# Flamingo block on one core: the keys that two chunks share, as two products on half rows in place of three

## The chip, the cores and the metric

One core of a Trainium2 chip runs the whole kernel. The metric is device time in microseconds (us) of one execution; every time before the change comes from three runs, and every row from one further execution that was profiled.

## What is computed

A gated cross-attention block and a gated feed-forward block, in float32, on x of 2 x 2048 x 512, with a context of 77 keys per batch, 16 heads of 32, and a hidden width of 1536:

```python
x = x + tanh(g_xattn) * attention(layernorm(x), ctx, ctx)   # softmax(q k / sqrt(32), causal) v, then Wo
x = x + tanh(g_ffn)   * ffn(layernorm(x))                   # (silu(x Wg) * (x Wu)) Wd, weights int / 127
```

## The kernel before

A float32 operand of a product is kept as two fp32r rows, a rounded one ("high") and a remainder ("low"), and a product is the sum of three: high by high, low by high, high by low (`CROSS`). A high row is a copy by ACT with rounding (`t_high`, `m_high`, L760 and L775), a low row a subtraction by DVE (`t_low`, `m_low`, L1043 and L1055). Both read the bank in PSUM that PE filled.

**Attention** goes through 8 blocks of 512 queries; step n (1 to 7) computes scores, softmax and queries for block n and, beside it, the products with V and the output projection of block n-1. Block 0 has a code of its own (`first_block`), and the values and projection of block 7 follow the last step. A block has 4 tiles of 128 queries. In a tile there are 16 heads of 77 keys; 8 heads make a unit of 616 columns, 4 heads a group of 308. The weights of a tile, 128 queries by 1232 columns, are turned by PE in pieces of 128 x 128 (`transpose_p`, L1563), 10 a tile, in three parts r = 0, 1, 2 of 4, 4 and 2 pieces, called p(t, r). The parts take turns in two PSUM banks (`t_bank`). A part's chain is: PE turns (`t_full`), ACT rounds (`p_high`, `t_hi`), DVE subtracts (`p_low`, `t_free`). Pieces start at the columns `CS` of a unit; the third one (256 to 383) holds the last 52 keys of the unit's first group and the first 52 of its second.

`values` (L1603) makes one group's 32 x 4 rows of outputs for all 512 queries: 3 pieces by 3 products, 9 products of 128 x 512, in `m_bank[m % 2]`. It waits for `t_free` of the parts it reads, and by `m_wait` for the bank that the group two before used, which ACT rounds (`m_high` into aT) and DVE subtracts (`v_low`).

The order of the work is written out by hand for each engine; all of it is in-order. In `step`:

- PE (L1738): scores of tile 0; values 0 to 3; scores of tile 1; p(0,0), p(0,1); projection 0; p(0,2); projection 1; scores of tile 2; p(1,0) ... ; scores of tile 3; p(2,0), p(2,1); query 0; p(2,2); query 1; query 2; p(3,0); query 3; p(3,1); p(3,2). Query i+2 waits until query i's bank is free.
- ACT (L867): exponentials of a tile's second unit (`exp1(t)`, 8 instructions), then p(t-1, 2), the last part of the tile before; query 0 is rounded in the middle of `exp1` of tile 3.
- DVE (L1272): `denominator1(t)` waits for `exp1(t)`, then p(t-1, 2), statistics of a later block, `residual`, then `shift(t+1)`: the largest score of the next tile and the shifted scores that ACT's exponentials read. `shift0` is L1070 to L1079. After tile 3's shift come p(2,0), p(2,1), statistics, the remainder of query 0 (`q_low`), p(2,2), statistics, the remainder of query 1.

So p(0,2) stands on ACT and DVE between tile 1's exponentials and tile 2's largest score, p(1,2) between those of tiles 2 and 3, and p(3,2) stands on DVE ahead of the next step's first largest score.

V's rows reach their places (heads side by side, keys at the row of their piece, zeros elsewhere) by small DMAs on SP's queue, one per entry of `V_PLACES`, 12 per batch (L423). ACT then waits for all of a batch (`v_high`, L753), in the order of `first_block` before q(2) and p(3,0).

Of the kernel before, what the change touches and what calls it, by code (L numbers as in the profile page):

```python
# [5 lines left out]
def flamingo_gated_block(  # L6
# [45 lines left out]
    TB = TT * P  # L52
# [4 lines left out]
    GK = HG * SK  # L57
    UH = H // 2
    HK = UH * SK
    SH = 2 * (GK - 2 * P)  # L60
    CS = [0, P, 2 * P, 2 * P + SH, 3 * P + SH]
    CU = len(CS)
    NC = 2 * CU
    NV = 3 * G
    MH = HID // P
    EXACT = 2.0 ** 10
# [23 lines left out]
    def t_base(n):  # L90
        return 12 * n
# [9 lines left out]
    T_P2 = t_base(NB)  # L101
    M_LAST = m_base(NB)
# [4 lines left out]
    with ctx:  # L107
        def sb(name, shape, dt=f32, where=ctx):
            return where.enter_context(nc.sbuf_tensor(name, shape, dt))
# [50 lines left out]
        with ExitStack() as b1:  # L160
            e = sb("e", [P, 2, H, SK], f32, b1)
            V = sb("V", [P, B, 2, NV, P], f32r, b1)
# [27 lines left out]
            avg = sb("avg", [P, P], f32, c0)  # L190
        with ExitStack() as c1:
            pT = sb("pT", [P, 2, NC, TB], f32r, c1)
            xs = sb("xs", [P, KD, TB], f32, c1)
        with ExitStack() as c2:
            wide_raw = sb("wide_raw", [P, KD * 2 * HID], i32, c2)
# [21 lines left out]
        t_bank = [psum[:, 4, :], psum[:, 5, :]]  # L217
        m_bank = [psum[:, 6, :], psum[:, 7, :]]
# [77 lines left out]
        def v_places():  # L296

            places = []
            for odd in range(2):
                for c in range(3):  # L300
                    start = CS[2 * odd + c]
                    for j in range(HG):
                        first = (odd * HG + j) * SK
                        lo = max(first, start)
                        hi = min(first + SK, start + (SH if 2 * odd + c == 2 else P))
                        if lo < hi:
                            places.append((odd, c, j, lo - start, lo - first, hi - lo))
            return places

        V_PLACES = v_places()  # L310
        P_PARTS = ((0, 4), (4, 4), (8, 2))

        def too_wide(eng):

# [415 lines left out]
        def _(act):  # L730
# [26 lines left out]
            def wo_high(j):  # L757
                split_hi(wo_in, wo[:, 0, 2 * j:2 * j + 2], x_res[:, 2 * j:2 * j + 2, :])

            def t_high(i, slot, dst, parts=4):  # L760

                act.wait_ge(t_full, i + 1)
                src = t_bank[slot % 2][:, 0:parts * P].rearrange("p (c n) -> p c n", c=parts)
                nc.scalar.activation(dst, src, ACT.Copy).then_inc(t_hi, 1)  # L764

            def x_high_t(n, k):
# [2 lines left out]
                nc.scalar.activation(xT[:, 0, k, :], xs[:, k, :], ACT.Copy).then_inc(x_hi, 1)  # L769

            def p_high(n, t, r, at):
                first, parts = P_PARTS[r]
                t_high(t_base(n) + at, at, pT[:, 0, first:first + parts, t * P:(t + 1) * P], parts)

            def m_high(i, slot, dst):  # L775

# [252 lines left out]
        def _(dve):  # L1029
# [10 lines left out]
                dve.wait_ge(w_hi, i)  # L1040
                nc.vector.tensor_tensor(dst, src, hi.bitcast(f32), ALU.subtract).then_inc(w_split, 1)

            def t_low(i, slot, dst, hi, parts=4):  # L1043

                dve.wait_ge(t_hi, i + 1)
                src = t_bank[slot % 2][:, 0:parts * P].rearrange("p (c n) -> p c n", c=parts)
                nc.vector.tensor_tensor(dst, src, hi.bitcast(f32), ALU.subtract).then_inc(t_free, 1)  # L1047

            def p_low(n, t, r, at):
                c = slice(t * P, (t + 1) * P)  # L1050
                first, parts = P_PARTS[r]
                rr = slice(first, first + parts)
                t_low(t_base(n) + at, at, pT[:, 1, rr, c], pT[:, 0, rr, c], parts)

            def m_low(hi_count, slot, dst, hi):  # L1055

# [487 lines left out]
        def _(pe):  # L1544
            def product(dst, terms):

                for j, (stat, mov) in enumerate(terms):
                    last = nc.tensor.matmul(dst, stat, mov, start=(j == 0), stop=(j == len(terms) - 1))  # L1548
                return last
# [9 lines left out]
            def m_wait(i):  # L1559
                if not (isinstance(i, int) and i < 2):  # L1560
                    pe.wait_ge(m_free, i - 1)

            def transpose_p(n, t, r, at):  # L1563

                if r < 2:
                    pe.wait_ge((p0_ready, p1_ready)[r], 4 * n + t + 1)
                t_wait(t_base(n) + at)
                rows = e[:, t % 2].rearrange("p h k -> p (h k)")
                first, parts = P_PARTS[r]
                for j in range(parts):  # L1570
                    u, c = divmod(first + j, CU)
                    start = u * HK + CS[c]
                    last = nc.tensor.transpose(t_bank[at % 2][:, j * P:(j + 1) * P], rows[:, start:start + P],  # L1573
                                               ident[:, :])
                last.then_inc(t_full, 1)
# [26 lines left out]

            def values(i, m, b, split):  # L1603

                pe.wait_ge(t_free, split)
                m_wait(i)
                product(m_bank[m % 2][:, :],
                        [(V[:, B - 1 - b, a, 3 * m + c, :], pT[:, d, CU * (m // 2) + 2 * (m % 2) + c, :])
                         for c in range(3) for a, d in CROSS]
                        ).then_inc(m_full, 1)  # L1610

            def project(i, t):
                m_wait(i)
# [124 lines left out]
            def step(n, b, b_before, masked, more):  # L1738
                base = m_base(n)

                def p(t, r):
                    transpose_p(n, t, r, 3 * t + r)

                def o(t):
                    project(base + 4 + t, t)

                def q(m):
                    if more:
                        query(base + 8 + m, m)

                scores(n, 0, b, masked, (base - 2, base))
                for m in range(G):
                    values(base + m, m, b_before, t_base(n) - 2 + min(m, 2))
                scores(n, 1, b, False)
                p(0, 0)
                p(0, 1)
                pe.wait_ge(m_free, base + 4)
                pe.wait_ge(wo_split, 2)
                o(0)
                p(0, 2)  # L1760

# [24 lines left out]
                p(3, 0)  # L1786
                q(3)
                p(3, 1)
                p(3, 2)
# [7 lines left out]
                    step(n, b, b, False, True)  # L1797
            step(NB - 1, B - 1, B - 1, False, False)
            for m in range(G):
                values(M_LAST + m, m, B - 1, T_P2 - 2 + min(m, 2))  # L1800
                if m == 1:
                    turn(0, B22)
            turn(0, B21)
# [155 lines left out]
```

## Time and profile before

| | |
|---|---|
| median of 3 runs | 874.59 us (873.66 to 875.28) |
| the profiled execution: its own time | 874.07 us |
| its span, first to last instruction | 872.3 us |
| TensorE's granted clock, mean | 1.00 of 2.4 GHz |
| PE, DVE, ACT busy | 98%, 75%, 53% of the span |

The attention part ends at about 372 us of the span; the rest is the feed-forward part, which the change does not touch. Times in the rows are us from the span's start, then us of duration; an entry x8 merges eight instructions in a row; what stands in brackets is idle time before the instruction and what ended it. PEld is the load of a product's fixed operand, which runs beside the product before it.

### The profile page before, as it was taken

What the parts mean: (1) busy time and instruction counts of PE and PEld (TensorE: products, weight loads), DVE (VectorE), ACT (ScalarE), POOL (GpSimd) and SP (SyncE); (2) the same over time, 40 slices, a digit from 0 to 9 for tenths busy, and PEclk for the clock granted to TensorE, in tenths of its full rate; (3) what the DMA queues carried; (4) which work ended last, traced back from release to release, by engine and by line L of the source; (5) the groups of instructions that cost most, each with busy time, mean ns of one, the idle gap of its engine ahead of it and who ended that gap; (6) DMA issues with size and microseconds to landing.
All of it is one profiled execution on the core that took longest, in us unless ns stands there. A gap on an engine that the chain in (4) does not pass through costs nothing.

```text
span 872.3 us, 12869 instructions
## 1 busy us (share of the span) xinstructions
PE 855.0 (98%) x4087; PEld 707.9 (81%) x4087; DVE 652.8 (75%) x1081; ACT 460.5 (53%) x1130; POOL 402.3 (46%) x344
## 2 busy tenths in 40 slices
PE   8999999999999999999999999999999999999997
PEld 7678888888888887788888888888888888888876
DVE  5988877778786877679688478788487877587882
ACT  5687575666666757446056264165362364460550
POOL 4665555556564664437144444155253255251350
PEclk9999999999999999999999999999999999999999
DMA  9233847272728131567333256043265143243302
GB/s 334 73 109 118 276 152 248 84 240 93 233 97 277 68 113 51 198 235 265 115 123 133 96 190 249 12 165 121 79 248 182 47 164 113 96 166 116 97 31 98
DMA packets 60406, 128.73 MB, mean 148 GB/s; under 512 B 7616, under 2 KB 20416, under 8 KB 60352
## 3 DMA queue, kind: packets, MB, share of 16 engines
q1 hardware_dynamic: 58960, 125.95, 41.7%
q10 hardware_dynamic: 1392, 2.10, 0.7%
q8 instruction: 29, 0.48, 0.2%
q14 instruction: 25, 0.20, 0.1%
HBM read 99.93 MB, written 27.79 MB: 146 GB/s over the span
## 4 chain that ended last, share of the span: by engine, by line
PE 87%; DVE 6%; ACT 3%; issue 1%; DMA 1%; POOL 1%; ACTq 0%; DVEq 0%
PE psum L1814 34%; PE psum L1548 29%; PE psum L1864 18%; PE psum L1573 4%; DMA gates<-g_ffn 1%; PE psum L1657 1%; ACT e L791 1%; POOL hT L696 1%; DVE bn L1034 1%; DVE e L1076 1%; DVE K L1128 1%; DVE mx L1073 1%; DVE qT L1058 0%; DVE pT L1047 0%; DVE aT L1058 0%
## 5 line engine op out<-in xcount | busy, mean ns | idle before, releaser
L1814 PE MATMUL psum<-xv,ring 128*128 128x512 f32 x1344 | 308.2, 390 | 0.9 <-ACT a L964 0.7
L1814 PEld LDWEIGHTS psum<-xv,ring 128*128 128x128 f32 x1344 | 251.5, 188 | 55.1 <-ACT a L964 1.1
L696 POOL TENSOR_TENSOR hT<-th,hT 128x512 fp32r<-128x512 f32 x48 | 86.3, 1798 | 201.2 <-ACT hT L984 201.2
L1864 PE MATMUL psum<-w_d,hT 128*128 128x512 f32 x768 | 177.7, 391 | 1.3 <-POOL hT L696 0.8
L1864 PEld LDWEIGHTS psum<-w_d,hT 128*128 128x128 f32 x768 | 143.7, 188 | 32.6 <-POOL hT L696 2.0
L554 POOL TENSOR_TENSOR e<-e,rden 128x616 f32<-128x616 f32 x64 | 77.9, 1217 | 110.4 <-DVE rden L1110 73.8
L791 ACT ACTIVATE e<-psum,nmx,q_scale 128x77 f32<-128x77 f32 x256 | 102.6, 427 | 2.3 <-DVE nmx L1090 2.2
L952 ACT ACTIVATE a<-psum 128x512 f32<-128x512 f32 x48 | 28.7, 599 | 131.7 <-PE psum L1814 131.4
L1428 DVE SCALAR_TENSOR_TENSOR acc<-psum,gate_ffn,acc 128x512 f32<-128x512 f32 x64 | 47.7, 750 | 65.1 <-PE psum L1864 65.1
L1548 PE MATMUL psum<-wo,aT 128*128 128x512 f32 x384 | 95.2, 399 | 0.5 <-DVE aT L1058 0.5
L1548 PE MATMUL psum<-xT,wq 128*128 128x512 f32 x360 | 89.0, 398 | 0.4 <-DVE qT L1058 0.4
L1548 PEld LDWEIGHTS psum<-wo,aT 128*128 128x128 f32 x384 | 70.0, 188 | 14.6 <-DVE aT L1058 0.8
L1548 PEld LDWEIGHTS psum<-xT,wq 128*128 128x128 f32 x360 | 65.6, 188 | 14.6 <-DVE qT L1058 1.9
L696 POOL TENSOR_TENSOR hT<-c,hT 128x512 fp32r<-128x512 f32 x48 | 62.1, 1293 | 22.4 <-ACT hT L984 22.4
L764 ACT ACTIVATE pT<-psum 128x512 fp32r<-128x512 f32 (+1 forms) x96 | 49.8, 531 | 36.2 <-PE psum L1573 36.2
L1548 PE MATMUL psum<-pT,V 128*128 128x512 f32 x288 | 68.1, 392 | 0.6 <-DVE aT L1058 0.6
L1548 PE MATMUL psum<-K,qT 128*128 128x308 f32 x384 | 63.7, 310 | 2.1 <-ACT e L791 2.1
L1548 PEld LDWEIGHTS psum<-pT,V 128*128 128x128 f32 x288 | 53.3, 188 | 12.5 <-DVE aT L1058 1.1
L1548 PEld LDWEIGHTS psum<-K,qT 128*128 128x128 f32 x384 | 56.8, 189 | 6.5 <-ACT e L791 3.0
L1392 DVE SCALAR_TENSOR_TENSOR th<-th,c 128x512 f32<-128x512 f32 x48 | 56.0, 1166 | 7.1 <-ACT th L977 4.3
L984 ACT ACTIVATE hT<-th 128x512 fp32r<-128x512 f32 x48 | 30.4, 633 | 53.9 <-DVE th L1405 53.9
L1047 DVE TENSOR_TENSOR pT<-psum,pT 128x512 fp32r<-128x512 f32 (+1 forms) x96 | 55.6, 588 | 2.5 <-ACT pT L764 1.0
(110 smaller groups left out, 1204.6 us busy)
## 6 DMA issues: line engine op xcount, KB each, us to landing
ring<-w_var SPq DMA_DIRECT2D x48, 896.0 KB, 4.6
w_var<-stage SPq DMA_DIRECT2D x12, 896.0 KB, 4.6
x_ln<-x SPq DMA_DIRECT2D x32, 256.0 KB, 4.6
x_res<-x SPq DMA_DIRECT2D x32, 256.0 KB, 5.0
x_mid<-x_res SPq DMA_DIRECT2D x32, 256.0 KB, 2.0
x<-x_mid SPq DMA_DIRECT2D x16, 512.0 KB, 5.6
acc<-x_mid SPq DMA_DIRECT2D x16, 512.0 KB, 6.4
out<-acc SPq DMA_DIRECT2D x32, 256.0 KB, 2.0
```

The costliest lines, as they stand in the source:

```text
L554: nc.gpsimd.tensor_tensor(e[:, t % 2, hs], e[:, t % 2, hs], rden[:, t % 2, hs].unsqueeze(2).to_broadcast([P, UH, SK]), ALU.mult).then_inc( ...
L696: nc.gpsimd.tensor_tensor(hT[:, 1, i % HH, j, :], h[:, :], hT[:, 0, i % HH, j, :].bitcast(f32), ALU.subtract).then_inc(h_lo, 1)
L764: nc.scalar.activation(dst, src, ACT.Copy).then_inc(t_hi, 1)
L791: last = nc.scalar.activation(e[:, t % 2, UH + h, :], s_bank[1][:, h // HG, (h % HG) * SK:(h % HG + 1) * SK], ACT.Exp, bias=nmx[:, t % 2, ...
L984: nc.scalar.activation(hT[:, 0, i % HH, j, :], h[:, :], ACT.Copy).then_inc(h_hi, 1)
L1047: nc.vector.tensor_tensor(dst, src, hi.bitcast(f32), ALU.subtract).then_inc(t_free, 1)
L1392: nc.vector.scalar_tensor_tensor(th2[:, :], th2[:, :], 1.0, c22[:, :], ALU.add, ALU.mult)\
L1428: nc.vector.scalar_tensor_tensor(acc[:, t, :], m_bank[t % 2][:, :], gate_ffn[:, 0:1], acc[:, t, :], ALU.mult, ALU.add).then_inc(m_free, 1)
L1548: last = nc.tensor.matmul(dst, stat, mov, start=(j == 0), stop=(j == len(terms) - 1))
L1573: last = nc.tensor.transpose(t_bank[at % 2][:, j * P:(j + 1) * P], rows[:, start:start + P], ident[:, :])
L1814: last = nc.tensor.matmul(psum[:, bank, :], stat, mov, start=start and j == 0, stop=j == len(terms) - 1, skip_group_check=not start)
L1864: last = nc.tensor.matmul(m_bank[t % 2][:, :], hT[:, a, m, t // TT, (t % TT) * P:(t % TT + 1) * P], w_d[:, HH * h + m, :], start=m == 0 an ...
```

## The change

The third piece of a unit now starts at column 244 (`GK - HP`), so that the first group's last 52 keys lie in rows 12 to 63 and the second group's first 52 in rows 64 to 115 of the turned piece. For it a tile `pR` is kept in place of two pieces of pT: for each group it has the rounded rows in one half of the partitions and the remainder rows of the same keys in the other half. V's rows of those keys are placed in both halves (two more entries of `V_PLACES` per batch). `values` makes the first two pieces with three products each, and the shared one with two (V's high and V's low by pR), 8 products in place of 9. The parts are p(t,0) = the four whole pieces of unit 0, p(t,1) = those of unit 1, p(t,2) = the shared pieces of both. ACT's `p_high` and DVE's `p_low` of part 2 become two instructions of 64 partitions each in place of one of 128; DVE's write into the other half. `values` waits at its start for its unit's part alone, and ahead of the last two products for part 2 of tile 3.

```diff
-    SH = 2 * (GK - 2 * P)
-    CS = [0, P, 2 * P, 2 * P + SH, 3 * P + SH]
+    HP = P // 2
+    CS = [0, P, GK - HP, HK - 2 * P, HK - P]
+    CE = [P, 2 * P, HK - 2 * P, HK - P, HK]
+    CB = [0, P, 2 * P, HK - 2 * P, HK - P]
     CU = len(CS)
-    NC = 2 * CU
+    FULL = (0, 1, 3, 4)
+    NC = 2 * len(FULL)
...
                         if lo < hi:
-                            places.append((odd, c, j, lo - start, lo - first, hi - lo))
+                            places.append((odd, c, j, lo - CS[at], lo - first, hi - lo))
+                            if at == CU // 2:
+                                row, key, rows = places[-1][3:]
+                                places.append((odd, c, j, (row + HP) % P, key, rows))
...
             def p_high(n, t, r, at):
-                first, parts = P_PARTS[r]
-                t_high(t_base(n) + at, at, pT[:, 0, first:first + parts, t * P:(t + 1) * P], parts)
+                c = slice(t * P, (t + 1) * P)
+                if r < 2:
+                    t_high(t_base(n) + at, at, pT[:, 0, 4 * r:4 * r + 4, c])
+                    return
+                act.wait_ge(t_full, t_base(n) + at + 1)
+                src = t_bank[at % 2][:, 0:2 * P].rearrange("p (u n) -> p u n", u=2)
+                for odd in range(2):
+                    rows = slice(odd * HP, odd * HP + HP)
+                    last = nc.scalar.activation(pR[rows, :, odd, c], src[rows], ACT.Copy)
+                last.then_inc(t_hi, 1)
...
             def p_low(n, t, r, at):
...
+                dve.wait_ge(t_hi, t_base(n) + at + 1)
+                src = t_bank[at % 2][:, 0:2 * P].rearrange("p (u n) -> p u n", u=2)
+                for odd in range(2):
+                    rows = slice(odd * HP, odd * HP + HP)
+                    other = slice((1 - odd) * HP, (1 - odd) * HP + HP)
+                    last = nc.vector.tensor_tensor(pR[other, :, odd, c], src[rows], pR[rows, :, odd, c].bitcast(f32),
+                                                   ALU.subtract)
+                last.then_inc(t_free, 1)
...
-                first, parts = P_PARTS[r]
-                for j in range(parts):
-                    u, c = divmod(first + j, CU)
-                    start = u * HK + CS[c]
+                starts = [r * HK + CS[c] for c in FULL] if r < 2 else [u * HK + CS[CU // 2] for u in range(2)]
+                for j, start in enumerate(starts):
...
             def values(i, m, b, split):
 
+                u, odd = divmod(m, 2)
+                pe.wait_ge(t_free, split - 2 + u)
+                m_wait(i)
+                for c in range(2):
+                    for a, d in CROSS:
+                        nc.tensor.matmul(m_bank[m % 2][:, :], V[:, B - 1 - b, a, 3 * m + odd + c, :],
+                                         pT[:, d, 2 * m + c, :], start=c == 0 and a + d == 0, stop=False)
                 pe.wait_ge(t_free, split)
-                m_wait(i)
-                product(m_bank[m % 2][:, :],
-                        [(V[:, B - 1 - b, a, 3 * m + c, :], pT[:, d, CU * (m // 2) + 2 * (m % 2) + c, :])
-                         for c in range(3) for a, d in CROSS]
-                        ).then_inc(m_full, 1)
+                for a in range(2):
+                    last = nc.tensor.matmul(m_bank[m % 2][:, :], V[:, B - 1 - b, a, 3 * m + 2 - 2 * odd, :],
+                                            pR[:, u, odd, :], start=False, stop=a == 1)
+                last.then_inc(m_full, 1)
...
-                    values(base + m, m, b_before, t_base(n) - 2 + min(m, 2))
+                    values(base + m, m, b_before, t_base(n))
...
-                values(M_LAST + m, m, B - 1, T_P2 - 2 + min(m, 2))
+                values(M_LAST + m, m, B - 1, T_P2)
```

## Rows read from the trace of the kernel before

**Rows 1.** The page: engines' busy time and share, then the chain that ended last.

```profile
PE 855.0 (98%) x4087; PEld 707.9 (81%) x4087; DVE 652.8 (75%) x1081; ACT 460.5 (53%) x1130; POOL 402.3 (46%) x344
...
PE psum L1814 34%; PE psum L1548 29%; PE psum L1864 18%; PE psum L1573 4%; DMA gates<-g_ffn 1%; PE psum L1657 1%; ACT e L791 1%; POOL hT L696 1%; DVE bn L1034 1%; DVE e L1076 1%; DVE K L1128 1%; DVE mx L1073 1%; DVE qT L1058 0%; DVE pT L1047 0%; DVE aT L1058 0%
```

**Rows 2.** Waits, 103 to 313 us (steps 2 to 6): total us, times, longest.

```profile
PEld psum L1548 <- DVE qT L1058: 1.9, 8, 0.3
```

**Rows 3.** Timeline of PEld in step 3: values, query 2, query 3.

```profile
147.56 8.06 PEld L1548 LDWEIGHTS psum<-pT,V 128*128 128x128 f32 x36
...
180.91 2.60 PEld L1548 LDWEIGHTS psum<-xT,wq 128*128 128x128 f32 x12 [0.31 <-DVE qT L1058]
...
184.10 2.60 PEld L1548 LDWEIGHTS psum<-xT,wq 128*128 128x128 f32 x12
```

**Rows 4.** Timeline of ACT in step 3: p(0,2) behind tile 1's exponentials.

```profile
163.45 0.42 ACT L764 ACTIVATE pT<-psum 128x256 fp32r<-128x256 f32 x1
```

**Rows 5.** Timeline of DVE in step 3: from p(0,2) to queries 0 and 1.

```profile
163.90 0.43 DVE L1047 TENSOR_TENSOR pT<-psum,pT 128x256 fp32r<-128x256 f32 x1
164.24 0.69 DVE L1034 BATCH_NORM_STATS2 bn<-x_ln 128x6 f32<-128x512 f32 x1
...
180.17 0.69 DVE L1058 TENSOR_TENSOR qT<-psum,qT 128x512 fp32r<-128x512 f32 x1
...
182.73 0.69 DVE L1058 TENSOR_TENSOR qT<-psum,qT 128x512 fp32r<-128x512 f32 x1
```

**Rows 6.** Instructions of K's parts by line: ns min/median/max, first and last start.

```profile
L748 ACT ACTIVATE K<-psum x16: 274/291/293, 15.4 to 21.8; 32x154 fp32r<-32x154 f32 x16
...
L1128 DVE TENSOR_TENSOR K<-psum,K x16: 276/314/324, 17.9 to 28.5; 32x154 fp32r<-32x154 f32 x16
```

**Rows 7.** Timeline of ACT, then of DVE, where K's parts follow one another.

```profile
17.30 2.43 ACT L748 ACTIVATE K<-psum 32x154 fp32r<-32x154 f32 x8
...
17.91 2.62 DVE L1128 TENSOR_TENSOR K<-psum,K 32x154 fp32r<-32x154 f32 x8
```

**Rows 8.** Groups by form: the parts' instructions of 512 and 256 columns on DVE.

```profile
L1047 DVE TENSOR_TENSOR pT<-psum,pT 128x512 fp32r<-128x512 f32 x64 | 42.9, 671 | 0.7 <-ACT pT L764 0.7
...
L1047 DVE TENSOR_TENSOR pT<-psum,pT 128x256 fp32r<-128x256 f32 x32 | 13.5, 421 | 1.8 <-ACT pT L764 0.3
```

**Rows 9.** Timeline of DVE at the start of step 3: p(3,1) and p(3,2), largest, aT.

```profile
146.60 1.01 DVE L1047 TENSOR_TENSOR pT<-psum,pT 128x512 fp32r<-128x512 f32 x2
...
147.53 0.79 DVE L1073 TENSOR_REDUCE mx<-psum 128x8 f32<-128x616 f32 x1
...
150.59 0.69 DVE L1058 TENSOR_TENSOR aT<-psum,aT 128x512 fp32r<-128x512 f32 x1 [0.33 <-ACT aT L778]
```

**Rows 10.** Timeline of PEld: values in step 2 (third group), step 4, and the tail.

```profile
109.56 1.93 PEld L1548 LDWEIGHTS psum<-pT,V 128*128 128x128 f32 x9 [0.69 <-DVE aT L1058]
...
189.75 8.05 PEld L1548 LDWEIGHTS psum<-pT,V 128*128 128x128 f32 x36
...
350.55 3.97 PEld L1548 LDWEIGHTS psum<-pT,V 128*128 128x128 f32 x18
```

**Rows 11.** Timeline of DVE: step 4's first largest, and p(3,2) in the tail.

```profile
189.33 0.79 DVE L1073 TENSOR_REDUCE mx<-psum 128x8 f32<-128x616 f32 x1
...
351.27 0.43 DVE L1047 TENSOR_TENSOR pT<-psum,pT 128x256 fp32r<-128x256 f32 x1 [0.35 <-ACT pT L764]
```

**Rows 12.** V's second batch in block 0: SP's DMAs by line; a DMA's issue to landing.

```profile
L424 SPq DMA_DIRECT2D v_late<-v_keys x12: 764/843/876, 43.9 to 53.4; - x12
...
x_mid<-x_res SPq DMA_DIRECT2D x32, 256.0 KB, 2.0
```

**Rows 13.** Block 0, timelines: ACT's rounding of V and its p(3,0), PEld's p(3,2).

```profile
56.70 1.54 ACT L755 ACTIVATE V<-v_late 128x1536 fp32r<-128x1536 f32 x1
...
59.22 0.60 ACT L764 ACTIVATE pT<-psum 128x512 fp32r<-128x512 f32 x1 [0.50 <-PE psum L1573]
...
60.59 0.20 PEld L1573 LDWEIGHTS psum<-ident,e 128*128 128x128 f32 x2 [1.09 <-DVE pT L1047]
```

More of the change, by code:

```diff
@@ L192, in flamingo_gated_block @@
             pT = sb("pT", [P, 2, NC, TB], f32r, c1)
+            pR = sb("pR", [P, 2, 2, TB], f32r, c1)
             xs = sb("xs", [P, KD, TB], f32, c1)
@@ L300, in v_places @@
                 for c in range(3):
-                    start = CS[2 * odd + c]
+                    at = 2 * odd + c
                     for j in range(HG):
                         first = (odd * HG + j) * SK
-                        lo = max(first, start)
-                        hi = min(first + SK, start + (SH if 2 * odd + c == 2 else P))
+                        lo = max(first, CB[at])
+                        hi = min(first + SK, CE[at])
                         if lo < hi:
-                            places.append((odd, c, j, lo - start, lo - first, hi - lo))
+                            places.append((odd, c, j, lo - CS[at], lo - first, hi - lo))
+                            if at == CU // 2:
+                                row, key, rows = places[-1][3:]
+                                places.append((odd, c, j, (row + HP) % P, key, rows))
             return places
         V_PLACES = v_places()
-        P_PARTS = ((0, 4), (4, 4), (8, 2))
         def too_wide(eng):
@@ L758, in wo_high, with t_high @@
                 split_hi(wo_in, wo[:, 0, 2 * j:2 * j + 2], x_res[:, 2 * j:2 * j + 2, :])
-            def t_high(i, slot, dst, parts=4):
+            def t_high(i, slot, dst):
                 act.wait_ge(t_full, i + 1)
-                src = t_bank[slot % 2][:, 0:parts * P].rearrange("p (c n) -> p c n", c=parts)
+                src = t_bank[slot % 2][:, :].rearrange("p (c n) -> p c n", c=4)
                 nc.scalar.activation(dst, src, ACT.Copy).then_inc(t_hi, 1)
@@ L1041, in split_lo, with t_low @@
                 nc.vector.tensor_tensor(dst, src, hi.bitcast(f32), ALU.subtract).then_inc(w_split, 1)
-            def t_low(i, slot, dst, hi, parts=4):
+            def t_low(i, slot, dst, hi):
                 dve.wait_ge(t_hi, i + 1)
-                src = t_bank[slot % 2][:, 0:parts * P].rearrange("p (c n) -> p c n", c=parts)
+                src = t_bank[slot % 2][:, :].rearrange("p (c n) -> p c n", c=4)
                 nc.vector.tensor_tensor(dst, src, hi.bitcast(f32), ALU.subtract).then_inc(t_free, 1)
@@ L1050, in p_low @@
                 c = slice(t * P, (t + 1) * P)
-                first, parts = P_PARTS[r]
-                rr = slice(first, first + parts)
-                t_low(t_base(n) + at, at, pT[:, 1, rr, c], pT[:, 0, rr, c], parts)
+                if r < 2:
+                    rr = slice(4 * r, 4 * r + 4)
+                    t_low(t_base(n) + at, at, pT[:, 1, rr, c], pT[:, 0, rr, c])
+                    return
+                dve.wait_ge(t_hi, t_base(n) + at + 1)
[6 more added lines that the diff above has]
+                last.then_inc(t_free, 1)
             def m_low(hi_count, slot, dst, hi):
@@ L1568, in transpose_p @@
                 rows = e[:, t % 2].rearrange("p h k -> p (h k)")
-                first, parts = P_PARTS[r]
-                for j in range(parts):
-                    u, c = divmod(first + j, CU)
-                    start = u * HK + CS[c]
+                starts = [r * HK + CS[c] for c in FULL] if r < 2 else [u * HK + CS[CU // 2] for u in range(2)]
+                for j, start in enumerate(starts):
                     last = nc.tensor.transpose(t_bank[at % 2][:, j * P:(j + 1) * P], rows[:, start:start + P],
```

## The prediction

> **What bounds the kernel now.** I read the page first: PE is busy for 98% of the span, and the chain that ended last lies on PE for 87% of it [rows 1]. Read alone, this says that every product taken off PE is won. But a busy PE is only the first suspect. The list of waits of steps 2 to 6 says who is level with it: PE waits for DVE's remainders of the queries, 8 times and 1.9 us in all [rows 2], and the timeline of step 3 shows the largest of these where query 2 begins: 0.31 us idle until DVE had freed query 0's bank [rows 3]. So in a step PE and a second chain arrive at query 2 together. I followed that chain back on DVE and ACT: query 0's remainder at 180.17 stands in DVE's queue behind tile 3's work [rows 5], that behind tile 2's exponentials, that behind p(1,2), and so on to p(0,2), which ACT begins at 163.45, right behind tile 1's exponentials [rows 4], and DVE at 163.90, when ACT has ended [rows 5]. Its start is the end of `values` (the fourth group's remainder stands ahead of tile 1's largest score on DVE). What the change adds to p(0,2) or p(1,2) is added to this chain, and PE has no room for it.
>
> **What goes.** Each block's 36 products with V become 32. Step 3's 36 loads take 8.06 us [rows 3], 0.224 us a product, so 0.90 us per block and 7.2 us for eight blocks, if PE alone decided.
>
> **What one split part costs.** Before: ACT's p(0,2) takes 0.42 us [rows 4]; DVE's next instruction starts 0.34 us after p(0,2) did, 164.24 less 163.90 [rows 5]. After, each is two instructions of the same 256 columns on half the partitions. Half the partitions don't halve the time: 32 partitions by 154 columns take 314 ns on DVE [rows 6], and 421 less 102 columns at the slope between the two forms, 250 ns for 256 columns [rows 8], gives 321. So two full durations each. Then comes how close the two stand. Ordinary neighbours on DVE overlap: 671 and 421 ns together took 1.01 us [rows 8, 9], 0.08 less than their sum. No row has a remainder written into the other half. The nearest rows are K's parts, which go from one group of partitions to another: 8 took 2.62 us on DVE and 2.43 on ACT [rows 7], 0.33 and 0.30 each, against durations of 0.314 and 0.291 [rows 6], so there is no overlap but a gap of some 0.015. Between the bounds (overlapped and not) I take K's, since here too each instruction starts in other partitions than the one before it. ACT then ends 0.41 us later, and DVE needs two times 0.44 where 0.34 stood, 0.54 more: 0.95 us per part, one behind the other, because DVE waits for both of ACT's.
>
> At the ACT half a rule stands against the rows. K's eight on ACT keep 0.30 us apart at 0.291 of duration, no overlap [rows 6, 7]. The Trainium skill ("ScalarE: Activation LUTs", section "What ACT_TABLE_LOAD costs") has neighbouring ACTIVATEs overlap by about 93 ns, without an exception for other partitions; by it the sum would be lower by an estimated 2 x 0.093 x 7 = 1.3 us. I go by the rows.
>
> **The sum, step 3.** At its start p(3,1), p(3,2) and the largest score stand on DVE at 146.60 and 147.53 [rows 9]: 0.93 before, 0.69 + 0.44 + 0.44 = 1.57 after, so 0.64 later. That chain (largest, exponentials, group 0's rounding) ends with group 0's remainder, 150.59 + 0.69 = 151.28 [rows 9], then 151.92, and group 2 needs its bank. PE would be there at 147.56 + 16 x 0.224 = 151.14, before at 18 x 0.224, 151.59 [rows 3]. So group 2 starts 0.35 later, not 0.45 earlier. Group 3 hangs on group 1's remainder, which the same chain moves, and starts some 0.4 later; its own product less leaves `values` ending about 0.2 later. The 0.90 us are gone. Then p(0,2) and p(1,2): 1.9 us. Then query 3: it starts at 184.10 [rows 3], 0.68 after query 1's remainder ended (182.73 + 0.69 [rows 5]); p(2,2), which stands ahead of that, takes 0.95 more: 0.3 us. Step 3: 0.2 + 1.9 + 0.3 = 2.4 us slower.
>
> The other steps, by the same working: step 2 waited for group 0's remainder already, 0.69 us on the load queue [rows 10], so there the 0.64 comes whole, less a product: 0.4 + 1.9 + 0.3 = 2.6. Step 4 adds the causal mask; its products start at 189.75 [rows 10], 0.42 after its largest score [rows 11], which covers part: -0.2 + 1.9 + 0.3 = 2.0. Steps 5 and 6 as step 3, 2.4 and 2.2 (an estimate: step 6 has other statistics). Step 1 I put at 1.7 (like step 4, with less DVE work ahead of query 1), step 7, without queries, at 0.4 + 1.9 = 2.3. In the tail p(3,2) is all that PE waits for: DVE had it at 351.27 [rows 11], now 0.41 later and 0.88 long, to 352.56, and the seventh product would start at 350.55 + 6 x 0.22 = 351.9 [rows 10]: 0.7 us of new wait against 0.9 saved, -0.2. Sum: 1.7 + 2.6 + 2.4 + 2.0 + 2.4 + 2.2 + 2.3 - 0.2 = 15.4 us.
>
> **Block 0.** Four more small DMAs go on SP's queue, at 0.84 us each, 3.4 us for the second batch, whose last was issued at 53.4 [rows 12]. It had to land before 56.70, when ACT rounded it [rows 13]; with 2.0 us from issue to landing, a row of other DMAs [rows 12], it lands at 58.8. ACT's `v_high` then waits 2.1 us in front of query 2's rounding and p(3,0). ACT had 0.50 of idle there, and PE waited for exactly that part (1.09 idle at 60.59 [rows 13]): 1.6 us. Bounds by landing: 1.0 to 2.9. The split parts of block 0 lie inside this wait. What stands behind on SP (the next block's x, the first weights) is read a step later, or after step 1's values; if that cover went, up to 3.4 us.
>
> **At nothing:** the wait for part 2 ahead of the seventh product. In step 3 it would be met at 146.60 + 1.57 = 148.17, and PE gets there at 147.56 + 6 x 0.224 = 148.90; the products before it cover it, by 0.7 us, and where they don't, group 2's wait is longer anyway. The turned pieces, 10 per tile, stay as many.
>
> Total: 15.4 + 1.6 = 17.0 us. The profiled execution's own time is 874.07, 0.5 under the median of 874.59; I put it on the median: 891.6 us.
>
> **The rivals.** (a) *The halves overlap* as ordinary neighbours do. Per part then 0.32 on ACT and 0.34 on DVE, 0.66; the first largest score moves by 0.34 and not 0.64, `values` ends 0.2 earlier, query 3 isn't late. A step costs -0.2 + 1.3 = 1.1, seven with the tail 7.7, block 0 1.6: 883.9. For it: it holds for all 128-partition rows; against it: K's parts. The Trainium skill ("VectorE: DVE Perf Modes", section "Two Vector instructions with no wait between them") is against it too: an instruction that starts in another group of 32 partitions than the one before is held until that ends. By that rule K's rows agree. (b) *PE stays the bound*, which ends faster: the chain of DVE and ACT has room after all, because its idle times (ACT's between its bursts) absorb what is added. Then 7.2 is won, less block 0's 1.6 and the tail's 0.7: 4.9, 869.7 us. It decides where a part's cost stays under half of the 0.90 that a block saves, 0.45 us on the chain; against it stand 0.66 even when overlapped, and PE's idle at query 2. (c) *Half of it is absorbed*: p(1,2) or p(0,2) is not on the chain, because a wait for PE lies between. Some 0.95 x 7 less: 885. (d) *The change doesn't do what it says*: the products are 32 per block by the code, but other copies of V's rows could stall elsewhere in block 0; within 1.5 us of the forecast.
>
> **How the numbers follow.** Forecast (with d) 0.55, (a) 0.17, (c) 0.13, (b) 0.11, 0.04 for gains and losses that cancel. This measurement can tell about 0.2%, 1.7 us, from no change. Faster 0.11, same 0.04, slower 0.85. The range takes in the forecast with landing and gaps at their bounds, up to 897, and goes down through (c) and (a) to 880.
>
> **What would show it.** In the changed profile: 256 products of V; p(t,2) in pairs of 64 x 256, 0.41 and 0.43 us, without overlap; the period of step 3 up by about 2 us; PE's idle at query 2 at about 2 us and waits of `values` for aT in nearly every step; ACT idle in front of V's second rounding, some 2 us. The forecast is wrong if the pairs stand 0.3 us apart, if PE meets query 2 without more idle than before, or if the steps get shorter.

## The result: 18 us slower, and the profile after

The changed kernel takes 893.03 us (median, 892.79 to 895.97) where the kernel before took 874.90 beside it; the ratio is 1.0226, with a 95% interval of 1.0214 to 1.0239. The profiled execution took 892.79 us, with a span of 891.0, 18.7 more than before's. First the page: busy times, then the chain that ended last.

```profile
PE 854.7 (96%) x4055; PEld 699.6 (79%) x4055; DVE 671.7 (75%) x1113; ACT 473.6 (53%) x1162; POOL 401.9 (45%) x344
...
PE 63%; DVE 13%; ACT 13%; issue 6%; SPq 3%; DMA 1%; POOL 0%; ACTq 0%; DVEq 0%
```

The same line of the page before the change:

```profile
PE 87%; DVE 6%; ACT 3%; issue 1%; DMA 1%; POOL 1%; ACTq 0%; DVEq 0%
```

Against [rows 1], PE has 32 instructions fewer, DVE and ACT 32 more each. PE's share of the chain fell from 87% to 63%, and DVE and ACT have a quarter of it. DVE is busy 18.9 us more and ACT 13.1. By their shares, 75% and 53%, both have time to spare, yet the span rose by 18.7. The lines of part 2 (ns min/median/max, first and last start), ACT's and DVE's, then the products that read it:

```profile
L786 ACT ACTIVATE pR<-psum x64: 358/379/398, 42.4 to 370.9; 64x256 fp32r<-64x256 f32 x64
...
L1074 DVE TENSOR_TENSOR pR<-psum,pR x64: 417/422/430, 45.1 to 371.7; 64x256 fp32r<-64x256 f32 x64
...
L1635 PE MATMUL psum<-pR,V x64: 387/389/499, 65.8 to 378.9; 128*128 128x512 f32 x64
```

Half the partitions take as long as all of them on DVE (422 ns; 421 in [rows 8]) and nearly so on ACT (379; p(0,2) was 0.42 us in [rows 4]). How the pairs stand is seen in the timelines of step 3, for ACT and then DVE, from tile 1's largest score to tile 2's:

```profile
171.43 0.78 ACT L786 ACTIVATE pR<-psum 64x256 fp32r<-64x256 f32 x2
...
165.29 0.79 DVE L1096 TENSOR_REDUCE mx<-psum 128x8 f32<-128x616 f32 x1
...
172.24 0.86 DVE L1074 TENSOR_TENSOR pR<-psum,pR 64x256 fp32r<-64x256 f32 x2 [0.43 <-ACT pR L786]
173.13 0.69 DVE L1048 BATCH_NORM_STATS2 bn<-x_ln 128x6 f32<-128x512 f32 x1
...
174.86 0.79 DVE L1096 TENSOR_REDUCE mx<-psum 128x8 f32<-128x616 f32 x1
```

A pair takes twice its single duration and some 0.02 us more (0.78 for two of 0.379, 0.86 for two of 0.422), on both engines: no overlap. From ACT's start to DVE's next instruction it is 173.13 less 171.43, 1.70 us, where [rows 4, 5] have 164.24 less 163.45, 0.79. That is 0.91 more, and from one largest score to the next there are 9.57 us where 8.62 stood: 0.95 more, so nothing on the way absorbed it. These two in the trace before:

```profile
157.31 0.79 DVE L1073 TENSOR_REDUCE mx<-psum 128x8 f32<-128x616 f32 x1
...
165.93 0.79 DVE L1073 TENSOR_REDUCE mx<-psum 128x8 f32<-128x616 f32 x1
```

What PE does meanwhile, timeline of PEld, step 3:

```profile
155.25 1.26 PEld L1631 LDWEIGHTS psum<-pT,V 128*128 128x128 f32 x6
156.56 0.41 PEld L1635 LDWEIGHTS psum<-pR,V 128*128 128x128 f32 x2
...
159.84 1.24 PEld L1631 LDWEIGHTS psum<-pT,V 128*128 128x128 f32 x6 [1.06 <-DVE aT L1081]
...
161.92 1.22 PEld L1631 LDWEIGHTS psum<-pT,V 128*128 128x128 f32 x6 [0.38 <-DVE aT L1081]
...
178.24 0.20 PEld L1594 LDWEIGHTS psum<-ident,e 128*128 128x128 f32 x2 [0.99 <-DVE pT L1061]
...
187.73 0.20 PEld L1594 LDWEIGHTS psum<-ident,e 128*128 128x128 f32 x2 [1.39 <-DVE pT L1061]
...
190.81 2.60 PEld L1571 LDWEIGHTS psum<-xT,wq 128*128 128x128 f32 x12 [0.30 <-DVE qT L1081]
...
194.50 2.59 PEld L1571 LDWEIGHTS psum<-xT,wq 128*128 128x128 f32 x12 [0.47 <-DVE qT L1081]
```

PE waits 1.4 us for the remainders of groups 0 and 1, then 0.99 and 1.39 at p(1,2) and p(2,2), whose bank it needs back from p(1,0) and p(2,0), then at the queries. The list of waits of steps 2 to 6 (107 to 331 us; us in all, times, longest) has the same, where PE's largest entry in [rows 2] was 1.9 us:

```profile
PEld psum L1594 <- DVE pT L1061: 11.8, 10, 1.4
PE psum L1594 <- DVE pT L1061: 7.6, 10, 1.0
PEld psum L1631 <- DVE aT L1081: 6.7, 8, 1.8
PEld psum L1571 <- DVE qT L1081: 4.4, 13, 0.7
...
PEld psum L1635 <- DVE pR L1074: 0.3, 1, 0.3
```

The last line is the wait of its own ahead of the seventh product: 0.3 us in five steps.

### The profile page after: what moved, and what is told of

It reads as the page before. It is cut to its first block, busy times and chain, and to the rows that moved or that the text cites. A ratio compares the mean times of both kernels' runs of the same rounds, so it can differ in the third digit from the quotient of the medians.

```text
span 891.0 us, 12873 instructions
## 1 busy us (share of the span) xinstructions
PE 854.7 (96%) x4055; PEld 699.6 (79%) x4055; DVE 671.7 (75%) x1113; ACT 473.6 (53%) x1162; POOL 401.9 (45%) x344
## 4 chain that ended last, share of the span: by engine, by line
PE 63%; DVE 13%; ACT 13%; issue 6%; SPq 3%; DMA 1%; POOL 0%; ACTq 0%; DVEq 0%
PE psum L1841 34%; PE psum L1891 19%; ACT e L805 7%; PE psum L1571 6%; SPq L430 3%; PE psum L1631 2%; DVE e L1099 2%; DVE mx L1096 2%; DVE pR L1074 2%; DVE bn L1048 2%; ACT pT L770 1%; ACT pR L786 1%; DMA xs<-x_t 1%; PE psum L1684 1%; DVE qT L1081 1%
## 5 line engine op out<-in xcount | busy, mean ns | idle before, releaser
L1594 PE MATMUL psum<-ident,e 128*128 128x128 f32 x320 | 47.2, 276 | 16.1 <-DVE pT L1061 13.7
L1594 PEld LDWEIGHTS psum<-ident,e 128*128 128x128 f32 x320 | 37.1, 140 | 27.1 <-DVE pT L1061 20.3
L1631 PE MATMUL psum<-pT,V 128*128 128x512 f32 x192 | 50.9, 400 | 5.7 <-DVE aT L1081 5.7
L805 ACT ACTIVATION_READ_ACCUMULATOR e<-psum,nmx,q_scale 128x1 f32 x256 | 55.9, 218 | 0.0
```

Source lines behind the costliest of these rows:

```text
L805: last = nc.scalar.activation(e[:, t % 2, UH + h, :], s_bank[1][:, h // HG, (h % HG) * SK:(h % HG + 1) * SK], ACT.Exp, bias=nmx[:, t % 2, ...
L1631: nc.tensor.matmul(m_bank[m % 2][:, :], V[:, B - 1 - b, a, 3 * m + odd + c, :], pT[:, d, 2 * m + c, :], start=c == 0 and a + d == 0, stop= ...
```

## The experiments

Each row is one kernel; the ratio is to the kernel before as it ran beside that one. "Step" is a sixth of the time from the first load of `values` in step 1 to that in step 7, by the timeline of PEld; "values at" is the first of the two.

| kernel | median, us | ratio to before, 95% interval | values at | step, us |
|---|---|---|---|---|
| before | 873.6 to 874.9 | | 62.56 | 42.06 |
| after | 893.03 | 1.0226 [1.0214, 1.0239] | 64.32 | 44.77 |
| e1_whole_three | 873.15 | 0.9991 [0.9982, 1.0001] | 62.88 | 42.08 |
| e2_split_before | 892.40 | 1.0209 [1.0192, 1.0226] | 62.96 | 44.85 |
| e3_same_start | 881.60 | 1.0085 [1.0068, 1.0101] | 65.64 | 43.00 |
| e4_no_copies | 892.80 | 1.0216 [1.0199, 1.0233] | 62.86 | 44.81 |
| e5_whole_two | 872.60 | 0.9987 [0.9978, 0.9997] | 64.77 | 41.55 |
| e6_dve_split | 884.92 | 1.0130 [1.0113, 1.0147] | 62.93 | 43.68 |
| e8_after_order | 888.18 | 1.0167 [1.0150, 1.0184] | 64.50 | 43.58 |
| e9_after_order_v | 886.09 | 1.0152 [1.0135, 1.0169] | 62.98 | 43.78 |
| e7_before_order | 873.71 | 0.9999 [0.9990, 1.0008] | 62.35 | 42.01 |
| e10_before_order_v | 874.70 | 1.0011 [1.0002, 1.0020] | 62.61 | 42.16 |
| e11_whole_two_order | 872.82 | 0.9989 [0.9980, 0.9999] | 64.89 | 41.66 |

**The split or the rest?** The first run keeps the new pieces, the grouping and the wait, but makes part 2 whole, with three products and without V's second copies. The second puts only the split, in its own rows, into the kernel before.

```diff
 e1, on after
-                for odd in range(2):
-                    last = nc.scalar.activation(pR[rows, :, odd, c], src[rows], ACT.Copy)
+                nc.scalar.activation(pR[:, :, 0, c], src, ACT.Copy).then_inc(t_hi, 1)
...
-                    last = nc.vector.tensor_tensor(pR[other, :, odd, c], src[rows], pR[rows, :, odd, c].bitcast(f32),
+                nc.vector.tensor_tensor(pR[:, :, 1, c], src, pR[:, :, 0, c].bitcast(f32),
...
 e2, on before
+                for odd in range(2):
+                    rows = slice(odd * 64, odd * 64 + 64)
+                    last = nc.scalar.activation(pT[rows, 0, first:first + parts, t * P:(t + 1) * P], src[rows], ACT.Copy)
...
+                    last = nc.vector.tensor_tensor(pT[rows, 1, rr, c], src[rows], pT[rows, 0, rr, c].bitcast(f32),
+                                                   ALU.subtract)
```

> The changed kernel with part 2 rounded and subtracted by one instruction of 128 partitions each again, three products for the shared piece, and no second copies of V's rows: the new columns, the parts of 4, 4 and 2, and the wait ahead of the shared piece's products stay. Theory (the two split instructions on ACT and DVE cost the time, V's copies the rest): all of it goes, 874.5 to 876 us. Rival (the new pieces, parts or the wait itself cost): it stays near 893, at least above 885.

> The kernel before, with nothing changed but that part 2 is rounded and subtracted in two instructions of 64 partitions, each into its own rows; products, pieces and waits as before. Theory: the seven steps get slower as in the changed kernel, 16 to 17 us, and one to two more since no product is saved: 890 to 893. Rival (the pR operand, the wait or the pieces cost): 875 to 877.

The grouping and the wait cost nothing: 873.15, a step of 42.08; the time is a little under the expected 874.5 to 876, as the kernel before took 873.81 beside it. The split alone costs it all: 892.40, with all 36 products, inside the expected 890 to 893. Its timeline in step 3 shows the same pairs, without any write into the other half:

```profile
170.21 0.78 ACT L780 ACTIVATE pT<-psum 64x256 fp32r<-64x256 f32 x2
...
171.01 0.86 DVE L1068 TENSOR_TENSOR pT<-psum,pT 64x256 fp32r<-64x256 f32 x2 [0.42 <-ACT pT L780]
171.90 0.69 DVE L1042 BATCH_NORM_STATS2 bn<-x_ln 128x6 f32<-128x512 f32 x1
```

So the write into the other half costs nothing within the pair or behind it. It costs a little ahead of the pair: at the start of step 3, DVE's pair begins 0.71 us after p(3,1) in the change (155.01 less 154.30) and 0.60 here (153.54 less 152.94). And beside the change this run tells what the removed products are worth: a step of 44.85 with 36 products, 44.77 with 32. The 0.90 us taken off PE became 0.08, with that 0.11 against it.

**The starting partitions, or the number of instructions?** The next run lets both halves start in partition 0 from step 1 on. Left out is the second half, which gets the first one's rows; every instruction stands.

```diff
-                    rows = slice(odd * HP, odd * HP + HP)
+                    rows = slice(odd * HP, odd * HP + HP) if isinstance(n, int) and n == 0 else slice(0, HP)
```

> The changed kernel, with both of part 2's instructions starting in partition 0 on ACT and on DVE, inputs and output, from step 1 on (the second half of the rows is left out and the first done twice; block 0 as changed). As many instructions of the same size, but no change of partitions between neighbours. If half of the split's cost is that instructions in other partitions don't overlap (as K's parts): some 0.1 less on ACT and 0.2 less on DVE per part, 0.3 less at a step's start, 0.8 to 0.9 us a step, 886 to 888. If only their number and length count: 892 to 894.

It measured 881.60, below the expectation. Its timelines in step 3:

```profile
168.19 0.67 ACT L786 ACTIVATE pR<-psum 64x256 fp32r<-64x256 f32 x2
...
168.89 0.75 DVE L1075 TENSOR_TENSOR pR<-psum,pR 64x256 fp32r<-64x256 f32 x2 [0.32 <-ACT pR L786]
169.57 0.68 DVE L1048 BATCH_NORM_STATS2 bn<-x_ln 128x6 f32<-128x512 f32 x1
```

The pairs now take 0.67 and 0.75, less than twice 0.389 and 0.412 (the means of their lines), and DVE's next instruction overlaps too: 0.68 after the pair's start, where the change has 0.89. From ACT's start to there it is 1.38, not 1.70. The miss is of size: a step fell by 1.77, where 0.8 to 0.9 was expected. In step 3 the two parts gave 0.69 (24.77 less 24.08 from tile 1's largest score to query 0's remainder) for the 0.6 expected, the start of `values` 0.47 (8.38 less 7.91) for 0.3, and query 3, which the expectation had left out, 0.48 (3.69 less 3.21). Of the change's 19.9 us over e1, 11.4 (893.03 less 881.60) hang on the halves' starting in different partitions, the other 8.5 on there being two, with V's copies. That e3's `values` start late, at 65.64, comes from PE's clock, which fell there (last section), and not from the halves.

**Which engine?** Here ACT rounds part 2 whole and DVE subtracts in halves, in their own rows, with three products and no copies of V.

```diff
-                for odd in range(2):
-                    last = nc.scalar.activation(pR[rows, :, odd, c], src[rows], ACT.Copy)
+                nc.scalar.activation(pR[:, :, 0, c], src, ACT.Copy).then_inc(t_hi, 1)
...
-                    last = nc.vector.tensor_tensor(pR[other, :, odd, c], src[rows], pR[rows, :, odd, c].bitcast(f32),
+                    last = nc.vector.tensor_tensor(pR[rows, :, 1, c], src[rows], pR[rows, :, 0, c].bitcast(f32),
...
```

> As the run with whole instructions and three products, but DVE alone subtracts in two halves of 64 partitions (into their own rows); ACT rounds whole. It divides the split's cost between the engines. Theory: DVE's half is 0.54 per part, twice on the chain, plus 0.64 at a step's start and 0.3 at query 3; ACT's 0.4 per part goes: some 1.7 us a step, 887 to 888. If ACT's half were the larger, under 882.

884.92, with a step of 43.68: 1.60 over e1's, for the 1.7 expected. The 887 to 888 was added up too high: seven steps of 1.7 on e1's 873.15 are 885.1. DVE's half costs 11.8 us (884.92 less 873.15), ACT's the 7.5 from there to e2's 892.40. So both are on the chain, one behind the other.

**Block 0.** V's second copies are left out. The remainders of the shared keys' weights then meet no row of V, so that part of the product is missing; instructions and waits stay.

```diff
-                            if at == CU // 2:
-                                row, key, rows = places[-1][3:]
-                                places.append((odd, c, j, (row + HP) % P, key, rows))
```

> The changed kernel without the second copies of V's rows (24 small DMAs in place of 28; the remainders of the shared keys' weights are multiplied by zeros, so that part of the sum is left out). Theory: ACT's wait of 1.6 us in front of V's second rounding goes, 891.3 (1.5 to 1.9 less than the changed kernel). Rival (the copies are hidden): as the changed kernel, 893.

The traces show a gain, with `values` at 62.86 instead of 64.32 and a span of 889.7 instead of 891.0; each is the fastest execution of its kernel. The medians, 892.80 and 893.03, don't resolve it: e4's runs alone differ by 1.7 us. So the start of `values` is shown to move, and the gain in time is not. Block 0 of the changed kernel, timelines of SP, ACT and PEld:

```profile
45.43 12.18 SPq L430 DMA_DIRECT2D v_late<-v_keys  x14
...
58.84 1.49 ACT L761 ACTIVATE V<-v_late 128x1536 fp32r<-128x1536 f32 x1 [1.59 <-DMA v_late<-v_keys]
...
62.32 0.20 PEld L1594 LDWEIGHTS psum<-ident,e 128*128 128x128 f32 x2 [2.29 <-DVE pT L1061]
```

**What are the products worth without the split?** Whole instructions, two products, copies kept. Left out is the split and with it the right rows: the shared keys are multiplied with the wrong half of V.

```diff
 e5, on after
-                for odd in range(2):
-                    last = nc.scalar.activation(pR[rows, :, odd, c], src[rows], ACT.Copy)
+                nc.scalar.activation(pR[:, :, 0, c], src, ACT.Copy).then_inc(t_hi, 1)
...
-                    last = nc.vector.tensor_tensor(pR[other, :, odd, c], src[rows], pR[rows, :, odd, c].bitcast(f32),
+                nc.vector.tensor_tensor(pR[:, :, 1, c], src, pR[:, :, 0, c].bitcast(f32),
```

> The changed kernel with part 2 rounded and subtracted by one instruction of 128 partitions each, but still two products for the shared piece (the operand's rows are then not the right ones: what is left out is the split alone) and V's second copies. It shows what the four products less per block are worth when nothing is split. Theory: a step's start gains little, because values wait for the remainder of the group two before; the bound at query 2 is DVE's chain, which starts with the end of values: 0.2 to 0.5 us a step, less the copies' 1.7: 873 to 876. Rival (all that is taken off PE is won): 7.2 less, plus 1.7: 869 to 870.

With nothing split, the products bring 1.0 us on the kernel before (872.60 to 873.59), with 1.9 lost again in block 0 (64.77 less e1's 62.88). The time is just under the expected 873 to 876. A step is 0.53 shorter than e1's, not 0.90; 0.2 to 0.5 was expected. In step 3 the difference lies in `values` alone: from their start to the next scores it is 7.58 us for e1's 8.10, and the rest of the step is 34.13 for 34.15. Its waits, 100 to 325 us:

```profile
PEld psum L1624 <- DVE aT L1074: 3.7, 8, 1.1
PEld psum L1564 <- DVE qT L1074: 2.1, 9, 0.3
PEld psum L1624 <- issue: 1.9, 3, 1.2
PE psum L1624 <- DVE aT L1074: 1.7, 3, 0.8
```

In e1 the waits for aT are 1.1 and 0.6 there. `values`, made shorter, catches up with the remainders of groups 0 and 1.

**Another order.** ACT's and DVE's work on p(0,2) and p(1,2) is put where these engines otherwise wait for each other: ACT rounds it in the middle of the next tile's exponentials, DVE subtracts ahead of that tile's denominator. It was tried on the change, with V's second rounding at the end of block 0 as well, on the kernel before both ways, and on e5.

```diff
 ACT
-                    exp1(n, t)
-                    p(t - 1, 2)
+                    exp1(n, t, lambda: p(t - 1, 2))
...
 DVE
                 residual(n, 0)
-                denominator1(n, 1)
                 p(0, 2)
+                denominator1(n, 1)
...
 ACT, block 0, in e9 and e10
-                v_high(1)
                 q(2)
...
                 p(3, 2)
+                v_high(1)
```

> The changed kernel with part 2 of tiles 0 and 1 moved off the chain: ACT rounds it in the middle of the next tile's exponentials, DVE subtracts it ahead of the reciprocal that waits for these exponentials, where DVE sat idle. Nothing is left out. Theory (the split costs because it stands between a tile's exponentials and the next tile's largest): of 1.70 us between ACT's start of part 2 and DVE's next work 0.6 goes per tile, 1.2 a step, 883 to 886. If the cost is load on the engines rather than the place in the chain: 892 to 894.

> The same, and ACT rounds V's second batch at the end of block 0 rather than in front of query 2's rounding and p(3,0). Theory: ACT's wait for the copies and the rounding's 1.4 us leave the path to step 1: 2 to 3 us less than the run before this, 881 to 883. Rival (block 0 is bound elsewhere): no difference.

e8 is 4.9 us better than the change (888.18 less 893.03), less than expected, though its step is 1.19 shorter, as expected, which over six steps is 7.1. In step 7 it loses 2.0 (39.23 for 37.27). What is missing shows in its windows of one us (the window's length, busy time of PE, PEld, DVE, ACT and POOL, then PE's granted clock, DMA share, GB/s):

```profile
342.00:343.00 1.00, 0.09 (x1) 0.00 (x0) 0.95 (x3) 0.97 (x4) 0.53 (x1) 1.00 0.00 0
343.00:344.00 1.00, 0.00 (x0) 0.00 (x0) 0.33 (x1) 1.00 (x6) 0.00 (x0) 1.00 0.68 254
344.00:345.00 1.00, 0.95 (x4) 0.95 (x5) 0.94 (x2) 0.00 (x0) 0.69 (x1) 0.57 0.03 8
345.00:346.00 1.00, 1.00 (x6) 0.97 (x6) 0.97 (x4) 0.00 (x0) 0.90 (x3) 0.50 0.00 0
346.00:347.00 1.00, 1.00 (x7) 1.00 (x6) 0.90 (x2) 0.21 (x1) 1.00 (x2) 0.50 0.00 0
347.00:348.00 1.00, 1.00 (x6) 0.92 (x5) 0.90 (x2) 1.00 (x3) 1.00 (x2) 0.72 0.00 0
348.00:349.00 1.00, 1.00 (x6) 0.82 (x5) 0.96 (x3) 1.00 (x5) 0.81 (x2) 1.00 0.03 8
```

After PE's wait in step 7 the granted clock stood at 0.50, the lower level of 1.2 GHz, for over 3 us; the missing clock adds up to 1.7 us. From the values of step 7 to its end, e8 takes 560.2 us, e9 558.4 and the change 558.1. e9 had the same wait, and its clock stayed at the upper level:

```profile
342.00:343.00 1.00, 0.00 (x0) 0.00 (x0) 0.96 (x3) 0.99 (x5) 0.23 (x1) 1.00 0.00 0
343.00:344.00 1.00, 0.24 (x1) 0.24 (x2) 0.26 (x3) 0.71 (x4) 0.00 (x0) 1.00 0.70 262
344.00:345.00 1.00, 1.00 (x9) 1.00 (x9) 0.97 (x2) 0.00 (x0) 0.98 (x1) 1.00 0.00 0
```

So e9's 2.1 us less than e8, which would pass for a confirmed expectation, is only a small part due to V's rounding: `values` of step 1 start 1.52 earlier, but those of step 7 only 0.31 earlier (325.68 against 325.99); the rest lies where e8 had the lower clock. Step 1, 43.18 in e8 and 44.18 in e9, gave 1.0 back: `values` there wait 1.53 and 0.65 for aT, 0.80 and 0.39 in e8. The clock fell in more than the profiled execution, it seems: the four runs of e8 have a mean granted clock of 0.995 to 0.997, those of e9 of 0.998 to 0.999. Why it fell in the one and not in the other stays open.

> The kernel before, with only the order of the work on part 2 of tiles 0 and 1 of a group changed: ScalarE writes the rounded copy in the middle of the exponentials of the next tile, and VectorE subtracts ahead of the next tile's denominator. If the chain through part 2 sets a step's length before the change too, the 0.79 us from ScalarE's start to VectorE's next instruction fall to some 0.58, 0.2 less for each of two tiles, 0.4 a step at most, and the seven steps bring 1 to 3 us: 872 to 873.5 against 874.6. If TensorE already sets the length of the kernel before's step, nothing changes: 874 to 875, and an exponential that is 0.28 later for the copy in its middle can cost up to 0.3 a step (876).

> The same with the rounding of the second group's values moved to the end of block 0 on ScalarE, as in the last run on the changed kernel, which gained 2.1 us by it. In the kernel before, TensorE waited 1.09 us at block 0's last tile for what stood behind this rounding, so up to 1.1 us less than the run beside it: 871 to 872.5. If step 1 gives all of it back, the two are the same.

On the kernel before the order changes nothing (0.9999). From largest to largest the trace has 8.50 instead of 8.62, but PE was level with the chain, so a shorter chain alone gains nothing. e10 was expected to gain up to 1.1 and lost about 1; the expectation took e9's 2.1 for the rounding's, which it was not. Step 1 is 0.76 longer than e7's (42.81 for 42.05), with `values` waiting 0.56 and 0.43 for aT. The timeline of PEld at block 0's last part:

```profile
60.64 0.20 PEld L1572 LDWEIGHTS psum<-ident,e 128*128 128x128 f32 x2 [1.08 <-DVE pT L1046]
```

The wait of 1.09 in [rows 13] is still 1.08 when no rounding of V stands there. ACT had itself waited 0.50 for PE ahead of p(3,0), as these rows say: V's rounding was not late before the change, and it holds PE up only where it waits for the DMAs, as in the change (1.59). In e4, which issues two fewer per batch, ACT's rounding does not wait and PE's last part starts at 60.90.

> The run with whole instructions and two products, with the order of part 2's work changed as in the last two kernels. Left out as there: each instruction covers all 128 partitions and writes no other half, so the shared keys are multiplied with the wrong rows; the instructions and the 32 products stand. Without the order, this kernel's step is 0.5 us shorter than with three products, although TensorE has 0.9 less to do. If the chain through part 2 holds back the other 0.4, a chain that is shorter by up to 0.3 a step gives most of it back: 869.5 to 871.5 against the kernel before's 873.7. If the 0.4 is lost elsewhere (the waits of the third and fourth group's values for the remainder of the first two), nothing changes: 872 to 873.

No gain either (872.82), and the waits for aT stay (3.8 and 1.7 us). Steps 2 to 6 are e5's within 0.02; its step 1 is longer (42.27 for 41.69), as PE's clock fell at its start (last section). Of the two answers given ahead it is the second: e5's other 0.4 us are lost in `values`, not in the chain through part 2. No version here is clearly faster than the kernel before: e5 and e11 leave out the right rows, and e1's interval reaches past 1.

## Why the prediction was right

891.6 us was forecast and 893.03 measured, inside the range. The mechanism is the one forecast, and the terms can be set beside the two traces' 18.7 us, of which 17.0 were foreseen. Steps 1 to 7 are from one start of `values` to the next, the tail from the last one to the end of the span.

| | block 0 | 1 | 2 | 3 | 4 | 5 | 6 | 7 | tail |
|---|---|---|---|---|---|---|---|---|---|
| forecast | 1.6 | 1.7 | 2.6 | 2.4 | 2.0 | 2.4 | 2.2 | 2.3 | -0.2 |
| measured | 1.76 | 2.66 | 3.27 | 2.71 | 2.39 | 2.67 | 2.54 | 1.64 | -0.94 |

That the total came so close is in part luck. Steps 1 to 6 took 16.2 us for a forecast of 13.3, and step 7 and the tail, 1.4 under theirs, made up for half of this.

**One split part.** 0.95 by K's rows [rows 6, 7]; 0.91 on the chain, 0.95 from one largest score to the next. ACT's half was put at 0.41 later and came 0.36 later (DVE's start is 0.81 behind ACT's, 0.45 before), DVE's at 0.54 and came 0.55. That p(0,2) and p(1,2) add up was right to the tenth: from tile 1's largest score to query 0's remainder 22.86 us became 24.77, 1.91 for the 1.9.

**The start of step 3** was to end 0.2 later, and ended 0.29 later (8.38 from values to scores, 8.09 before). **Query 3** was put too small: 0.3 forecast, 0.5 measured (3.69 between queries 2 and 3, 3.19 in [rows 3]). In step 2 the same two terms missed: 0.6 for 0.4 at the start (9.55 for 8.96), 0.74 for 0.3 at query 3 (3.93 for 3.19).

**Step 1** was the worst term, 1.7 for 2.66. It was carried over from step 4; the prediction shows no row of step 1. The trace before has PE waiting there at p(0,2), p(1,2) and p(2,2) already (0.69, 0.31 and 0.36), so nothing was left to absorb; the change has 0.76, 1.37 and 1.91. It is the split and not block 0: e2, whose block 0 starts `values` only 0.4 later, has 45.16 for that step and before 42.33.

**Step 7 and the tail** were over by 0.7 each. In step 7 both split parts come as forecast: from the start of `values` to tile 3's largest score it is 26.60 us for 24.19, 2.4 for the 2.3. But 0.77 of it is gone by the tail (10.67 for 11.44), since PE's own work behind tile 3's scores takes the time before and after alike (from the last scores' second half to the tail 12.18 for 12.04): there p(1,2) is mostly not on the chain, and rival (c) holds for this one step. The tail itself was right: up to the first product of the feed-forward part it is 0.28 shorter (21.33 for 21.61), for the 0.2 forecast. The other 0.66 lies in the feed-forward part, which the change doesn't touch and which took 499.2 to 500.1 us in the thirteen traces, so that part of the offset is luck.

**PE's idle** was looked for in the wrong place. Forecast were about 2 us at query 2. They are at p(1,2) and p(2,2), a few instructions ahead, since these need the bank back from the same late queue of DVE. In the trace before, p(2,2) waited too, 0.25 us at 177.83, just ahead of query 2's 0.31. The sum is the same, as it was reckoned on the chain and not on PE.

**The wait of its own** ahead of the seventh product was put at nothing in a step and at 0.7 in the tail. It was 0.3 in steps 2 to 6 together and 0.79 in the tail, by the timeline of PEld there:

```profile
370.19 1.23 PEld L1631 LDWEIGHTS psum<-pT,V 128*128 128x128 f32 x6
372.21 0.30 PEld L1635 LDWEIGHTS psum<-pR,V 128*128 128x128 f32 x2 [0.79 <-DVE pR L1074]
```

**Block 0:** landing was forecast for 58.8, and ACT's rounding starts at 58.84; its wait is 1.59, for the 2.1 forecast, and PE's start 1.73 later (62.32 for 60.59), for 1.6.

**The rivals.** (a) is refuted for the change by the pairs' 0.78 and 0.86, and e3 is nearly its world: 883.9 worked out, 881.60 measured. So overlap is worth 11.4 us, where the prediction had 7.7 between forecast and rival. The rule of the Trainium skill that speaks for (a) at ACT ("ScalarE: Activation LUTs", "What ACT_TABLE_LOAD costs", some 93 ns of overlap) holds in e3, where the two overlap by 0.11 us, and not in the change, where the starts differ. The Trainium skill's rule for DVE ("VectorE: DVE Perf Modes", "Two Vector instructions with no wait between them") agrees with every pair here: held at other starts, not held at the same. (b) is refuted by e2, e5 and e11: PE's saving is worth 0.08 us a step under the split and about 0.5 without. (c) falls to the 1.91, except in step 7. (d) as well: 64 products from pR and 192 from pT make 256.

## What to carry to other kernels

Half the partitions were not half the time here: cutting one instruction of 256 columns in two by partitions added nearly a whole one (0.42 us on DVE, 0.38 on ACT), and as the two started in different partitions they didn't even overlap with their neighbours. Where one engine is busy for 98%, look for the chain that is level with it before trading work between engines; here 0.90 us off PE per block bought nearly nothing, while two instructions on DVE and ACT, engines with idle time, set the step. And read each step's own waits, since the same edit cost 1.64 us in step 7, 2.39 in step 4 and 3.27 in step 2.

## What was not expected

Changing the start partition cost the overlap on both sides of the pair. Behind it, DVE's next instruction starts 0.89 us after the pair's start, and 0.68 when the halves start alike. Ahead of it, at the start of step 3, the pair starts 0.71 after p(3,1) in the change, and 0.60 in e2 and e3, where its first half starts in partition 0 throughout. ACT loses the overlap as well, 0.78 against 0.67.

And PE's clock fell behind waits of like length in some traces and not in others. In block 0, e3 has the same wait as the change; the timelines of PEld, e3's, then the change's:

```profile
62.33 0.29 PEld L1595 LDWEIGHTS psum<-ident,e 128*128 128x128 f32 x2 [2.25 <-DVE pT L1061]
62.63 3.08 PEld L1572 LDWEIGHTS psum<-K,qT 128*128 128x128 f32 x12
...
62.65 1.71 PEld L1571 LDWEIGHTS psum<-K,qT 128*128 128x128 f32 x12
```

In e3 the granted clock stood at 0.50 there, from 63 to 65 us, and twelve loads took 3.08 us for 1.71; behind the change's wait of 2.29 it stayed at 1.00. It fell in the same way behind 2.78 us in e11 (block 0), 2.20 in e8 and 1.67 in e2 (both step 7), and stayed up behind 2.24 in e9 and 2.87 in e5. So the length of the one wait doesn't tell, and what does stays open. In e3 the fall alone made `values` start 1.3 us later than in the change (65.64 for 64.32).
